# First layer of a two-layer attention and expert network: another order of the logits, three score banks, a split tail of the choices, and clearing for the expert part moved ahead

### Which function is being tuned?

```python
# layer 1: per sequence, q = layernorm(x), k = v = ctx, all (128, 512)
s = jnp.einsum('bdn,bdm->bnm', q, k) / sqrt(128)
x = x + jnp.einsum('bvn,bnm->bvm', v, jax.nn.sigmoid(s))
# layer 2: E = 32 experts and 32 that return nothing, top 8, capacity 256
xf = layernorm(x)
scores = softmax(xf @ w_cls.T)
topk_idx = top_k(scores + bias, 8)
...
pos = place of each (token, expert) pair in its expert, in token order
buf[e, pos] = xf[token]                       # dropped where pos >= 256
y = (silu(buf @ w_gate) * (buf @ w_up)) @ w_down
x = x + (sum of y * weight) * (1 + weights of the choices >= 32)
# layer 3: causal attention, 16 heads; layer 4: ternary gated FFN
...
```

### What was edited?

In TensorE's order, a step i now turns the rows of sequence i first, then multiplies the output of i+1, then the logits of i, then values and scores of i+2, positions and places. At the start the output of sequence 1 comes before the rows of sequence 0 are turned. The turned rows share PSUM bank 2 with the turned values, which leaves bank 4 as a third score bank. ScalarE copies the turned rows at the start of its step. VectorE takes the maximum of the logits after the update in place of before it; `choose_and_place` is split into `choose`, `keep_weight` and `weigh`, and in the last step and the tail the maximum of sequence 15 and the places of 15 come ahead of the weights. The eight stores of the table are issued by SyncE and ScalarE, four each, and SyncE's waits for other stores come after them. The clearing of the gather buffers and of three banks, the bf16 identity, and one call of Silu stand in `stage_a`. In `stage_b` the first expert's gate and up products come before the turning of the second expert's rows.

```diff
-        score_bank = [g.psum[:, n, :] for n in range(2)]
+        score_bank = [g.psum[:, n, :] for n in (0, 1, 4)]
         vt_bank = g.psum[:, 2, :].rearrange("p (c n) -> p c n", c=NC)
         out_bank = g.psum[:, 3, :]
-        xrt_bank = g.psum[:, 4, :].rearrange("p (c n) -> p c n", c=NC)
+        xrt_bank = g.psum[:, 2, :].rearrange("p (c n) -> p c n", c=NC)
...
+        def store_table(eng, parts):
+            eng.wait_ge(table_kept, 1)
+            for k in parts:
+                rows_k = slice(k * DIGIT, (k + 1) * DIGIT)
+                eng.dma_start(g.slot_token.rearrange("(g k h l) o -> k h g (l o)", g=NG, h=DIGIT, l=DIGIT)[k],
+                              table[rows_k, :, rows_k]).then_inc(table_stored, 16)
...
                     store_weights(0, b)
+                store_table(sp, range(0, P // DIGIT, 2))
+                sp.wait_ge(table_stored, 16 * P // DIGIT)
+                sp.dma_start(table_rows[:], g.slot_token.rearrange("(r p) o -> r (p o)", p=P)).then_inc(table_in, 16)
                 sp.wait_ge(sums_set, 16 * 2 * B)
-
                 for s in range(2):
                     sp.wait_ge(xr_stored[s], 16 * B // 2)
...
+                pool.memset(g.ident_b[:], 0.0).then_inc(made, 1)
+                pool.wait_ge(made, 10)
+                pool.affine_select(out=g.ident_b[:], in_=g.ident_b[:], compare_op=ALU.not_equal, fill=1.0, base=0,
+                                   pattern=[[-1, P]], channel_multiplier=1).then_inc(made, 1)
...
+                for s in range(2):
+                    pool.memset(g.xg[s][:], 0.0).then_inc(made, 1)
+                pool.wait_ge(made, 13)
...
-                keep_input(0, 0)
                 for p, i in steps(act):
+                    keep_input(p, i)
                     if there(p, i + 2):
                         halve_values(p, i + 2)
                         tanhs(p, i + 2)
                         halve_rows(p, i + 2)
                     exponents(p, i)
-                    if there(p, i + 1):
-                        keep_input(p, i + 1)
                     if there(p, i - 2):
                         scale_places(p, i - 2)
                 for b in (B - 2, B - 1):
                     scale_places(0, b)
                 act.wait_ge(placed, B)
                 nc.scalar.copy(table[:], place_bank).then_inc(table_kept, 1)
+                store_table(act, range(1, P // DIGIT, 2))
+                nc.scalar.activation(scratch[:, 0:1], token_no[:], ACT.Silu)
...
+                    wait_from(pe, xrt_kept, UNROLL * p + j - 1)
...
+                        k = NC * b + n
+                        wait_from(pe, tanh_done, k - 2)
+                        nc.tensor.matmul(score_bank[k % 3], xn[j % 2][:, n * P:(n + 1) * P], ctx[j % UNROLL][:],
+                                         start=True, stop=True).then_inc(scores_done, 1)
...
-                def logits(p, j):
+                def turn_input(p, j):
                     b = UNROLL * p + j
                     pe.wait_ge(xr_ready, b + 1)
                     wait_from(pe, xrt_kept, b)
+                    pe.wait_ge(vt_kept, min(b + 2, B))
                     for c in range(NC):
                         last = nc.tensor.transpose(xrt_bank[:, c, :], xr[j % 2][:, c * P:(c + 1) * P], g.ident[:])
                     last.then_inc(xrt_ready, 1)
+
+                def logits(p, j):
+                    b = UNROLL * p + j
                     pe.wait_ge(xrt_kept, b + 1)
-
                     wait_from(pe, exp_done, b)
...
-                logits(0, 0)
                 for p, i in steps(pe):
+                    if (p, i) != (0, 0):
+                        turn_input(p, i)
                     if there(p, i + 1):
                         output(p, i + 1)
+                    if (p, i) == (0, 0):
+                        turn_input(0, 0)
+                    logits(p, i)
                     if there(p, i + 2):
                         turn_values(p, i + 2)
                         scores(p, i + 2)
                     if there(p, i - 1):
                         positions(p, i - 1)
-                    if there(p, i + 1):
-                        logits(p, i + 1)
...
+                    choose(p, j)
+                    keep_weight(p, j - 1)
+                    dve.drain()
+                    weigh(p, j)
+
+                def keep_weight(p, j):
+                    if there(p, j):
+                        t = j % 2
+                        wait_from(dve, weights_stored[t], 16 * (2 * p + j // 2))
+                        nc.vector.scalar_tensor_tensor(out=weight[t][:], in0=w[t][:, 0:E], scalar=factor[t][:],
+                                                       in1=fits[:], op0=ALU.mult, op1=ALU.mult).then_inc(weights_ready, 1)
+
+                def weigh(p, j):
+                    s = j % 2
+                    if there(p, j):
+                        then(dve, nc.vector.tensor_tensor(w[s][:], score[:], chosen[s][:], ALU.mult))
+                        then(dve, nc.vector.reduce_sum(w_sums[:], w[s][:].rearrange("p (k e) -> p k e", k=2), axis=AX_X))
+                        then(dve, nc.vector.tensor_tensor(w_sum[:], w_sums[:, 0:1], w_sums[:, 1:2], ALU.add))
+                        then(dve, nc.vector.tensor_scalar(w_sum[:], w_sum[:], ROUTE_EPS, 1.0 / ROUTE_SCALE, ALU.add, ALU.mult))
+                        then(dve, nc.vector.reciprocal(w_fac[:], w_sum[:]))
+
+                        then(dve, nc.vector.tensor_scalar(z_sum[:], w_sums[:, 1:2], w_fac[:], 1.0, ALU.mult, ALU.add))
+                        nc.vector.tensor_tensor(factor[s][:], z_sum[:], w_fac[:], ALU.mult)
+
+                def choose(p, j):
...
+                last_step = (B // UNROLL - 1, UNROLL - 1)
                 for p, i in steps(dve):
+                    if (p, i) == last_step:
+                        choose(p, i - 1)
+                        keep_weight(p, i - 2)
+                        maximum(p, i)
+                        dve.drain()
+                        weigh(p, i - 1)
+                        break
                     if there(p, i - 1):
                         choose_and_place(p, i - 1)
-                    maximum(p, i)
                     if there(p, i + 3):
                         statistics(p, i + 3)
                     if there(p, i + 1):
                         update(p, i + 1)
+                    maximum(p, i)
                     if there(p, i + 3):
                         normalise(p, i + 3)
                     if there(p, i + 1):
                         normalise_input(p, i + 1)
                 dve.drain()
-                choose_and_place(0, B - 1)
+                choose(0, B - 1)
+                keep_weight(0, B - 2)
                 dve.drain()
-                choose_and_place(0, B)
+                choose(0, B)
+                weigh(0, B - 1)
                 dve.drain()
+                keep_weight(0, B - 1)
 
                 nc.vector.tensor_scalar(g.both_halves[:], carry[B % 2][0:1, :], float(P), None, ALU.is_gt)
+                dve.wait_ge(tanh_done, NC * B)
+                for bank in (3, 4, 6):
+                    nc.vector.memset(g.psum[:, bank, :], 0.0)
...
+    g.xg, g.ident_b = g.two(own, "xg", [P, g.NH, g.D + g.E]), g.sb(own, "ident_b", [P, P], BF16)
...
-                for s in range(2):
-                    pool.memset(xg[s][:], 0.0).then_inc(cleared, 1)
-                pool.memset(ident_b[:], 0.0).then_inc(ident_made, 1)
-                pool.wait_ge(ident_made, 1)
-                pool.affine_select(out=ident_b[:], in_=ident_b[:], compare_op=ALU.not_equal, fill=1.0, base=0,
-                                   pattern=[[-1, P]], channel_multiplier=1).then_inc(ident_made, 1)
-                pool.wait_ge(cleared, 2)
...
                 keep_x(0, 0)
+                silu(0, 0)
                 keep_x(0, 1)
-                silu(0, 0)
...
-                pe.wait_ge(ident_made, 2)
-                pe.wait_ge(banks_cleared, 3)
                 turn(0, 0, both(pe, 0, 0))
+                gate_up(0, 0, both(pe, 0, 0))
                 turn(0, 1, both(pe, 0, 1))
-                gate_up(0, 0, both(pe, 0, 0))
...
-                for b in (up_bank[0], up_bank[1], y_bank[1]):
-                    nc.vector.memset(b, 0.0).then_inc(banks_cleared, 1)
```

More of the change, by code:

```diff
@@ L170, in stage_a @@
         vt_ready, vt_kept, xrt_ready, xrt_kept = sem("vt_ready"), sem("vt_kept"), sem("xrt_ready"), sem("xrt_kept")
-        scores_done, tanh_done = sems("scores_done"), sems("tanh_done")
+        scores_done, tanh_done = sem("scores_done"), sem("tanh_done")
         out_done, x_done, logits_done = sem("out_done"), sem("x_done"), sem("logits_done")
@@ L194, in load @@
                     wait_from(sp, halves_ready, b - UNROLL + 1)
-                    wait_from(sp, scores_done[1], 2 * (b - UNROLL + 1))
+                    wait_from(sp, scores_done, NC * (b - UNROLL + 1))
                     sp.dma_start(g.X[:, b, :], g.x_d[b]).then_inc(x_in[s], 16)
@@ L235, in _ @@
```

(27 more changed lines are left out.)

### Where does the old version spend its time?

How to read it: one execution, slowest core, us unless ns; L and a number is a source line. 1 busy time by engine, 2 the same in 40 slices (tenths; PEclk the granted TensorE clock), 3 DMA queues, 4 the chain that set the end, 5 groups by cost and what they waited for, 6 DMA issues and landing times. The chain is left out here.

```text
span 1071.1 us, 19249 instructions
## 1 busy us (share of the span) xinstructions
PE 934.0 (87%) x6485; PEld 772.4 (72%) x6485; DVE 725.0 (68%) x1634; ACT 527.0 (49%) x1333; POOL 293.4 (27%) x305
## 2 busy tenths in 40 slices
PE   6888888519988998898357999999999999999997
PEld 2444444308767776677147999999999999999996
DVE  2577776625788687877545766777777676877654
ACT  3344544314765566656263544556545455555322
POOL 1111111024666566654335510111111101111000
PEclk9899999758999999999765999999999999999999
DMA  3423337414999898987142400102020100200000
GB/s 102 130 100 100 122 108 254 163 30 142 275 318 291 254 322 251 319 269 209 39 165 90 147 2 30 51 2 80 2 80 1 54 27 2 79 2 21 1 21 20
DMA packets 85272, 125.17 MB, mean 117 GB/s; under 512 B 19030, under 2 KB 31382, under 8 KB 85168
## 3 DMA queue, kind: packets, MB, share of 16 engines
q1 hardware_dynamic: 70832, 113.76, 31.8%
q0 software_dynamic: 14336, 10.05, 4.7%
HBM read 108.20 MB, written 40.14 MB: 138 GB/s over the span
## 5 line engine op out<-in xcount | busy, mean ns | idle before, releaser
L858 PE MATMUL psum<-xT,w_gu 128*128 128x128 f32 x1216 | 144.4, 278 | 3.1 <-issue 2.9
L858 PEld LDWEIGHTS psum<-xT,w_gu 128*128 128x128 f32 x1216 | 140.5, 194 | 6.3 <-issue 5.9
L1299 PE MATMUL psum<-XT,w_gate 128*128 128x256 f32 x1024 | 136.5, 287 | 1.5 <-DVE XT L1427 1.5
L1299 PE MATMUL psum<-XT,w_up 128*128 128x256 f32 x1024 | 136.3, 286 | 0.0
L1299 PEld LDWEIGHTS psum<-XT,w_gate 128*128 128x128 f32 x1024 | 130.4, 193 | 4.7 <-issue 1.9
L762 POOL DMA_INDIRECT sums<-y,token_of x64 | 103.7, 1620 | 88.8 <-ACT y L823 47.6
L1299 PEld LDWEIGHTS psum<-XT,w_up 128*128 128x128 f32 x1024 | 126.7, 191 | 0.0
L1197 ACT ACTIVATE d_gate<-psum 128x512 f32<-128x512 f32 x64 | 38.2, 598 | 145.8 <-PE psum L1299 145.8
L1328 PE MATMUL psum<-w_proj,d_h_lo 128*128 128x512 f32 x256 | 104.3, 408 | 0.4 <-DVE d_h_lo L1448 0.4
L1328 PE MATMUL psum<-w_proj,d_h_hi 128*128 128x512 f32 x256 | 100.4, 392 | 0.0
L1181 ACT ACTIVATE att<-att,att_neg_max 128x128 f32<-128x128 f32 x240 | 93.2, 395 | 0.0
(11 more groups left out here) (166 smaller groups left out, 1782.4 us busy)
## 6 DMA issues: line engine op xcount, KB each, us to landing
w_gu<-in_L_ffn_w_gate_up SPq DMA_DIRECT2D x32, 1024.0 KB, 9.5
w_dn<-in_L_ffn_w_down SPq DMA_DIRECT2D x32, 512.0 KB, 6.9
q_raw<-in_L_ffn_w_gate_up SPq DMA_DIRECT2D x32, 256.0 KB, 5.5
X<-in_x SPq DMA_DIRECT2D x16, 256.0 KB, 2.9
ctx<-in_ctx SPq DMA_DIRECT2D x16, 256.0 KB, 3.5
routed_input<-xr SPq DMA_DIRECT2D x16, 256.0 KB, 2.0
sums<-X SPq DMA_DIRECT2D x16, 256.0 KB, 2.4
sums<-zero_rows SPq DMA_DIRECT2D x16, 256.0 KB, 3.7
```

Of the source, the lines that this page charges most:

```text
L858: last = nc.tensor.matmul(bank[:, f, n * P:(n + 1) * P], w_gu[j % 4][:, c, (f0 + f) * P:(f0 + f + 1) * P], xT[j % 2][:, c, n * P:(n + 1) * ...
L1299: last = nc.tensor.matmul(bank[:, j, :], w[:, PAIR * p + j, c, :], x[:, c, :], start=(c == 0 and k == 0), stop=(c == NC - 1 and k == 1))
```

### How fast was the old version?

| what | us |
|---|---|
| time, median of 3 runs (lowest, highest) | 1076.08 (1073.92, 1076.86) |
| the profiled execution: its own time | 1072.81 |
| its span | 1071.1 |
| PE / DVE / ACT / POOL busy, whole span | 934.0 / 725.0 / 527.0 / 293.4 |
| output of sequence 0 begins on PE / is added on DVE | 17.77 / 21.41 |
| output of sequence 1 begins / lasts | 27.79 / 6.11 |
| scores of sequence 2 begin on PE | 34.17 |
| scores of sequence 15 begin on PE | 188.71 |
| output of sequence 15 begins on PE | 195.86 |
| `table` copied on ACT, begins | 221.06 |
| first gather of `stage_b` begins | 233.12 |
| first turning of gathered rows on PE | 237.41 |

### What was expected?

No engine is full; with TensorE's wait for the copy hidden, VectorE paces the loop. Loop 12, start 5, choices 2.4, stores 1.8, clearing 2.8 and first products 1 sum to 25 us saved: 1051 us, between 1041 and 1061.

### What happened to the run time?

New time over old: 0.9698, so faster.

The changed kernel takes 1042.24 us (median; 1041.59 to 1043.13) against 1075.26 of the kernel before. The ratio is 0.9698, with a 95% interval of 0.9682 to 0.9714: 33 us faster, within 31 to 34. The profiled execution took 1041.66 us, its span is 1039.9, that is 31.2 less than before.

| stretch of the span, us | before | after | saved |
|---|---|---|---|
| start to the scores of sequence 2 | 34.17 | 26.25 | 7.9 |
| scores of sequence 2 to scores of sequence 15, 13 steps | 154.54 (11.89 each) | 131.38 (10.11 each) | 23.2 |
| scores of sequence 15 to the first gather of the experts | 44.41 | 41.43 | 3.0 |
| first gather to the end | 837.98 | 840.84 | -2.9 |

What follows compares the result with a forecast made beforehand.

Steps and rivals of the forecast that it cites:

- the start: Start of the first stage: output of sequence 1 waits only for the first update, not the logits; about 5 us saved.
- the tail: End of the loop to the first gather: split choices 2.4 us, stores 1.8 and clearing 2.8 saved.
- the experts' first products: Start of the expert part: one turning fewer ahead of the first products, 1 us saved.
- What bounds the loop: First-stage loop: no engine full; with ScalarE's 1.54 us copy hidden, VectorE paces it, its step 10.8 us, 0.44 a wait.
- the loop's term: First-stage loop, 13 steps: 10.5 us a step at full clock or 11.4, against 11.9; 6 to 18 us saved, 12 taken.
- the prediction's ring of waits: Loop, two steps: scores to exponents 1.7 us, VectorE's step 10.5, TensorE's turned rows to scores' end 8.9; 21.1 in all.
- the split choices: Tail after the loop: the weights leave the path of the choices, 2.4 us saved.
- the stores: Tail: stores issued by two engines take half of 3.61 us, 1.8 saved.
- the clearing: Head of the expert part: clearing leaves it; first gather came 3.13 us after it began, about 2.8 saved.
- The other side: Loop: denser TensorE work granted the lower clock throughout, 17 us a step, 1129 us in all; chance of slower 0.03.

### Why was the prediction right in its direction and short in its size?

The prediction was 1051 us, between 1041 and 1061, as a sum of 25 us. Measured are 1042.24 us, 33 less than before: inside the range, near its lower end. That it stayed inside is in part luck: the loop and the start gave 14 us more than forecast, the tail and the experts' first products 8 us less. Had these two come as forecast, the time would have been near 1034 us, below the range.

**Main cause.** The changed kernel is faster because its loop takes 10.11 us a step in place of 11.89, 23.2 of the 31.2 us between the two spans, and because its first steps are 7.9 us shorter. The new order (TensorE multiplies the next output between turning a sequence's rows and multiplying their logits; ScalarE copies the turned rows first; VectorE takes the maximum after its update) makes both: the kernel before with that order alone, and with two score banks, its old tail and its old start of the experts, had steps of 10.16 us and took 1049.54 us (0.974 to 0.981 of before). The changed kernel with the old order and two score banks had steps of 11.88 us and took 1069.96.

**What bounds the loop: right.** The prediction said that no engine was full, that the copy of the turned rows held TensorE for 1.54 us, and that with it hidden VectorE would pace the loop. 1.54 us was the longer of two waits that alternated, the other was 0.68:

```profile
181.71 1.10 PE L381 MATMUL psum<-wclsT,xrT 128*128 128x64 f32 x8 [0.68 <-ACT xrT L304]
```

Together they were 13.4 us in twelve steps. In the trace after, the logits follow the output without a wait, VectorE is busy for 10 of 12 us, and it waits for the exponents for 2.0 us in nine stretches of 12 us where it had waited for 15.6 in twelve.

**The size of the loop's term: the step that failed.** The prediction put a step at 10.5 us with a full clock and at 11.4 if every other output stayed slow, and took 12 us for the loop, the middle between 18 and 6. Measured are 23.2. Two things were wrong in it. First, the low clock was treated as something that may stay; it came with the standing still before the logits, which the change removes. The granted clock had been 0.86 in six of twelve stretches before, and was 1.00 throughout the loop after. With twelve useless transposes put into the gap of the kernel before, and otherwise only a wait that guards their bank, the clock was 1.00, every output took 3.65 us where six of fourteen had taken 4.8 to 5.4, and a step took 11.30 us: the clock alone was worth at least 7.6 us of the loop. The Trainium skill, "TensorE: Matmul & The Clock Gate", section "A second HAM failure mode: psum-queue depth-cycling", tells of a kernel in which micro-idles between groups of matmuls made the clock go up and down; the trace before agrees, with gaps of 0.7 to 1.5 us. Not every gap did it here: after the change TensorE still waits 0.5 to 1.4 us a step for the normalised rows, at a clock of 1.00. Second, VectorE's step was put at 10.5 us and measured 9.91: 0.86 us of the 10.8 read before were waits, 0.44 for GpSimd's root and 0.42 for TensorE's output, and both fell away. With 9.91 the prediction's ring of waits, which takes two steps (scores to exponents 1.7, VectorE's step 9.91, TensorE from turned rows to the end of the scores 8.9), gives 10.3 us a step, which is most of the way from 10.5 to the measured 10.11; the whole difference is about 5 us in 13 steps.

**The start: right in kind, too small.** Predicted were 5 us, since the output of sequence 1 need no longer wait for the logits. Measured are 7.9 to the scores of sequence 2, 0.8 of it an earlier landing of the first load. Here too the clock was left out: the output of sequence 1 took 3.67 us in place of 6.11, which ran at a granted clock of 0.50 from 28 to 32 us. Among five kernels with the new order (the change and four variants of it), the start counted from the first matmul was 21.1 to 22.7 us against 28.25, so 5.6 to 7.1 us.

**The other bank: not in the sum, and rightly so.** With the third score bank taken away again a step took 10.16 us in place of 10.11. The scores of a sequence got 0.1 us longer, but TensorE waits for VectorE anyway.

**The tail: its terms right, its neighbours missed.** Predicted were 2.4 us for the split choices, 1.8 for the stores and 2.8 for the clearing, 7 in all; the stretch to the first gather got only 3.0 shorter. From the copy of the table to `token_of` 6.44 us pass in place of 8.28: 1.84, as predicted. From `token_of` to the gather 1.51 in place of 3.78: 2.3. From the last normalising to the copy of the table 16.88 in place of 18.74, 1.9. Against them stands a wait of 3.08 us that the prediction did not see. VectorE writes the weights into two buffers in turn, so that a buffer is needed again two steps later, when its store must have landed. SyncE, which issues these stores, issues 7 MB of loads for the experts at the same step of the loop as before, and the store comes behind them. Written, issued and needed again, before and after:

```profile
173.54 0.25 DVE L523 SCALAR_TENSOR_TENSOR weight<-w,factor,fits 128x32 f32<-128x32 f32 x1
186.08 1.12 SPq L208 DMA_DIRECT2D routed_input<-weight  x1
197.51 0.24 DVE L523 SCALAR_TENSOR_TENSOR weight<-w,factor,fits 128x32 f32<-128x32 f32 x1
...
146.00 0.24 DVE L497 SCALAR_TENSOR_TENSOR weight<-w,factor,fits 128x32 f32<-128x32 f32 x1
159.93 0.55 SPq L215 DMA_DIRECT2D routed_input<-weight  x1
169.50 0.25 DVE L497 SCALAR_TENSOR_TENSOR weight<-w,factor,fits 128x32 f32<-128x32 f32 x1 [3.08 <-DMA routed_input<-weight]
```

Before, the store was issued 12.5 us after the weights were written and landed 10.0 us after that, 22.5 us in all; two steps of the loop, 24.0 us, hid it. After, it was issued 13.9 us late and landed 9.5 us later (2.1 is the median), 23.4 us in all, and two steps took only 20.4. With four weight buffers in place of two, the wait was gone, the stretch 3.0 us shorter and the time 1038.43 us. With the changed tail and the old, slower loop there was no such wait.

**The clearing was not free.** The prediction let it vanish from the path. GpSimd's clearing (1.94 us) now began 0.08 us before VectorE's last normalising, which took 2.14 us in place of 0.55. Done at the start, where VectorE mostly waits, it left the normalising at 0.55, and the stretch was 1.65 us shorter. From the last normalising to the copy of the table 18.74 us passed before, 17.26 with the new order alone, 16.88 after the change, and 15.29 with the clearing at the start. So the order gave 1.5 us here, the split choices 2.0 (2.4 were predicted), and the clearing took 1.6 back. The Trainium skill, "SBUF — State Buffer", section "Who interferes with whom", says that VectorE in its two-port modes and GpSimd hold one pair of ports in turn, the second fully blocked until the first is done. The trace agrees in that the normalising began after the clearing and ended 0.28 us after the end of it, 1.6 us later than alone; in which part of that time it stood still, no row shows.

**The experts' first products: not kept.** One turning fewer ahead of them was to give 1 us. They did begin 6.96 us after the first gather in place of 10.57, but the second expert's began 16.31 us after it in place of 16.52, and the expert part took as long as before: 305.8 us from the first gather to the first turned context of layer 3, before 305.0. In the six other kernels this stretch took 301.1 to 307.1 us, and the lowest was the kernel before with its gap filled, where nothing behind the loop is changed; so a term of 1 us cannot be read from it. The 2.1 us lost after that, to the end, lie at the start of the last part:

```profile
555.00:565.00 10.00, 10.00 (x74) 0.80 0.58 192
```

(PE's busy time, granted clock, DMA share, GB/s.) In the same ten microseconds, 50 to 60 us after the first turned context, the kernel before had a clock of 0.95. The instructions are the same. The last part took 533.0 us before and 534.3 to 535.5 in all seven other kernels, 534.5 and 535.5 in the two that have the old tail and the old start of the experts. So the loss is not a price of the moved clearing or products; why the clock rises later there was not tested.

**The other side** that the prediction named, a denser loop granted the lower clock throughout, is the reverse of what came: the denser loop got the full clock, 1.00 in every stretch of the loop.

### What carries over to other kernels?

Where an engine waits in each step for another one's copy, put independent work of the same step between the two halves, and price it by the ring of waits over all engines with the clock that the denser order will have: here gaps of 0.7 and 1.5 us in turn on TensorE went with another 0.6 us a step of slow matmuls. A cheap test is to fill the gap with useless matmuls: if the kernel gets faster, the clock is part of the price, and as the filler may itself be in the way, the gain is the least that the clock costs. When a loop gets faster, look at the transfers that its old step length hid, from the write of a buffer to its next use and with the time the store waits to be issued, and before moving an engine's work "off the path" look at what will run beside it.

### What was not expected of the hardware?

Twelve added transposes per step, 1.3 us of TensorE time each step, made the kernel 13 us faster (1075.19 to 1062.02). VectorE's `tensor_scalar` of 128x512 float32 in SBUF took 2.14 us beside two GpSimd memsets of together 1.95 us in the four kernels that had the two side by side, and 0.55 us in the four that had not. The first scores, with the same instructions, took 4.74 to 6.11 us from one kernel with the new order to another; their matmuls took 1061 ns at first and 592 ns later, and when that turned differed, with the granted clock at 1.00 in the profile all the while. A store of 16 KB, which in the median landed in 2.1 us, took 9.5 us after the change and 10.0 before when SyncE issued it behind 7 MB of loads.
